# Attention of 64 tokens to 2048 raw context rows: four score tiles on 64 partitions, or two on 128

## The chip, the cores and the metric

The kernel runs on 8 cores of one Trainium2 chip, one program on all of them with different data. Nothing is exchanged between the cores. The metric is the device time of the slowest core, in microseconds (us).

## The reference

The input x is 4 batches of 128 tokens with 128 features; ctx is 4 batches of 2048 rows with 128 features. Six blocks follow one another, each added to x or kept inside its own block as shown:

```python
x = x + _L0_xattn_ref(ctx_1024, _layernorm(x), mask, ...)   # 16 heads of 64, 2048 + 128 keys
x = x + _L0_attn_ref(_layernorm(x), ...)
x = x + _L0_ffn_ref(_layernorm(x), ...)
x = x + _L1_xattn_ref(_layernorm(x), ctx_1024)
x = x + _L1_attn_ref(_layernorm(x), ...)
x = x + _L1_ffn_ref(x, ...)
```

The change touches the fourth block alone. It has one head, no weights, no mask and no scale:

```python
scores = jnp.einsum('bld,bvd->blv', hidden_states, visual_hidden_state)
probs = jax.nn.softmax(scores, axis=-1)
return jnp.einsum('blv,bvd->bld', probs, visual_hidden_state)
```

## The kernel before

Two cores share a batch. In the tail of the kernel, which holds blocks two to six, each core works on 64 tokens (R = 64). The first block, a pipeline over 68 tiles of scores, takes the first two thirds of the span; the tail runs from 170 us to the end. The tail is a chain of small steps, and every engine has its own written order of instructions with semaphores between them.

The program of each engine is written out by hand. On TensorE (PE) results go to PSUM banks in the order of the list TAIL_FILLS (line 155): `start(name)` takes the next of five banks and waits until its reader of five fills ago is done, `full(ins)` signals that the bank holds its result, and `filled(engine, name)` is the reader's wait for it. On VectorE (DVE) `link` and `done` add a semaphore to an instruction and wait for it. `keep_warm(n)` issues n matmuls of bf16 zeros into a bank that nobody reads. `turn(a, b)` issues steps of the list TURNS: transposes of the last block's weights, four to a step, that ScalarE (ACT) then copies out. They are work for a later block, put between the steps of this one.

The fourth block, in the order of its steps (names begin with x_):

- VectorE and GpSimd (POOL) normalise the 64 tokens (`norm(LN_C, ...)`, line 1421; the power is a GpSimd instruction, line 1599). TensorE transposes them (x_hT, line 795) and VectorE copies them to hT, 128 features by 64 tokens.
- Scores: four fp32 matmuls, each 64 tokens by 512 keys with all 128 features as contraction (x_s0 to x_s3, line 800). Each fills 64 partitions of a bank. `rawT` holds the context with features on partitions, columns ordered so that tile t of 128 keys lies in columns 128t to 128t+127.
- VectorE takes the negated maximum of each quarter (line 1425), and ScalarE the exponential of each quarter with its own maximum as bias, with the sum accumulated (line 1108). Four small maxima are reduced to one (line 1427), and ScalarE makes four weights from them (line 1112).
- `turned(i)`: eight transposes of 64x128 into a bank as 128x64 (line 809), for i = 0 and 1, with a `keep_warm(1)` and a wait for the exponential ahead of each four. VectorE copies x_p0 out, ScalarE x_p1.
- `quarter(tl, i)`: for each quarter four matmuls of 128 keys by 64 tokens with 128 keys by 128 features, accumulated in one 128-column part of the bank x_o. `raw` holds the context with keys on partitions. 16 matmuls in all.
- VectorE makes the four final weights (lines 1432 to 1435) and adds the four weighted parts to the tokens (lines 1439 to 1443). The next `norm` begins at once.

An fp32 matmul appears in the trace as two weight loads and two matmul records. The notation 128*64 in a row is the part of the array that the instruction uses: 128 rows by 64 columns, so it writes 64 partitions. All matmuls of `mm` have line 462.

Of the kernel before, what the change touches and what calls it, by code (L numbers as in the profile page):

```python
# [22 lines left out]
ALU = mybir.AluOpType  # L23
ACT = mybir.ActivationFunctionType
# [3 lines left out]
P = 128  # L28
# [118 lines left out]
def low_engine(n):  # L147
# [9 lines left out]
              + ["x_hT", "x_s0", "x_s1", "x_s2", "x_s3", "x_p0", "x_p1", "x_o"]  # L157
# [6 lines left out]
def build(nc, A, out):  # L164
    with ExitStack() as ctx:
# [6 lines left out]
        def sem(name):  # L172
            return ctx.enter_context(nc.semaphore(name))
# [87 lines left out]
        W0, W1, W2 = arena[:, 0:2048], arena[:, 2048:4096], arena[:, 4096:6144]  # L261

# [69 lines left out]
        signalled = ["a_q", "f_log", "g_log"] + [f"{w}{i}" for w in ("f_h", "g_h", "x_s") for i in range(4)]  # L332
# [6 lines left out]
        x_max, x_exp = sem("x_negmax"), sem("x_exp")  # L339
        x_all, x_weight = sem("x_smallest_negmax"), sem("x_quarter_weights")  # L340
# [119 lines left out]
        def _(pe):  # L460
            def mm(o, l, r, start=True, stop=True):
                return pe.matmul(o, l, r, start=start, stop=stop)  # L462
# [238 lines left out]
            def start(name):  # L701

                n = TAIL_NUMBER[name]
                if n >= TB:
                    before = TAIL_FILLS[n - TB]
                    pe.wait_ge(*(freed[before] if before in freed else (read[before], 1)))
                return bank(name)

            def full(ins):
                ins.then_inc(tail_full, 1)  # L710
# [88 lines left out]
            for i in range(4):  # L799
                full(mm(start(f"x_s{i}")[0:R, :], hT[:, 0:R], rawT[:, 512 * i:512 * i + 512]))  # L800

            def turned(i):
                tl = start(f"x_p{i}")
                for j in range(8):
                    if j % 4 == 0:
                        keep_warm(1)
                        pe.wait_ge(x_exp, 2 * i + j // 4 + 1)
                    c = P * (8 * i + j)
                    last = pe.transpose(tl[:, R * j:R * j + R], W0[0:R, c:c + P], ident[0:R, 0:R])
                full(last)  # L810

            def quarter(tl, i):

                pe.wait_ge(read[f"x_p{i // 2}"], 1)
                for t in range(4 * i, 4 * i + 4):
                    last = mm(tl[0:R, P * i:P * i + P], W1[:, R * t:R * t + R], raw[:, t, :], t % 4 == 0, t % 4 == 3)
                return last

            turned(0)
            keep_warm(2)  # L820
            turned(1)
            tl = start("x_o")
            for i in range(4):
                last = quarter(tl, i)
            full(last)

# [88 lines left out]
        def _(act):  # L915
# [189 lines left out]
            for i in range(4):  # L1105
                act.wait_ge(x_max, i + 1)
                tl = filled(act, f"x_s{i}")
                act.activation(W0[0:R, 512 * i:512 * i + 512], tl[0:R, :], ACT.Exp, bias=st[0:R, 4 + i:5 + i],
                               accum_out=st[0:R, 8 + i:9 + i]).then_inc(x_exp, 1)

            act.wait_ge(x_all, 1)
            act.activation(sc8[0:R, 1, 0:4], st[0:R, 4:8], ACT.Exp, bias=st[0:R, 0:1], scale=-1.0).then_inc(x_weight, 1)
# [24 lines left out]
        def _(dve):  # L1137
# [285 lines left out]
            for i in range(4):  # L1423
                tl = filled(dve, f"x_s{i}")
                dve.tensor_reduce(st[0:R, 4 + i:5 + i], tl[0:R, :], AX.X, ALU.max, negate=True).then_inc(x_max, 1)
            dve.wait_ge(x_max, 4)
            dve.tensor_reduce(st[0:R, 0:1], st[0:R, 4:8], AX.X, ALU.min).then_inc(x_all, 1)
            copy_out("x_p0", W1[:, 0:512], bank("x_p0")[:, :])

            dve.wait_ge(x_exp, 4)  # L1430
            dve.wait_ge(x_weight, 1)
            link(dve.tensor_tensor(sc8[0:R, 2, 0:4], sc8[0:R, 1, 0:4], st[0:R, 8:12], ALU.mult))
            link(dve.tensor_reduce(st[0:R, 1:2], sc8[0:R, 2, 0:4], AX.X, ALU.add))
            link(dve.reciprocal(st[0:R, 2:3], st[0:R, 1:2]))
            link(dve.tensor_scalar(sc8[0:R, 0, 0:4], sc8[0:R, 1, 0:4], st[0:R, 2:3], None, ALU.mult))
            tl = filled(dve, "x_o")
            y = [tl[0:R, P * i:P * i + P] for i in range(4)]
            weight = [sc8[0:R, 0, i:i + 1] for i in range(4)]
            dve.scalar_tensor_tensor(own, y[0], weight[0], own, ALU.mult, ALU.add)
            link(dve.tensor_scalar(other, y[1], weight[1], None, ALU.mult))  # L1440
            link(dve.scalar_tensor_tensor(own, y[2], weight[2], own, ALU.mult, ALU.add))
            done(dve.scalar_tensor_tensor(other, y[3], weight[3], other, ALU.mult, ALU.add), "x_o")
            link(dve.tensor_tensor(own, own, other, ALU.add))
# [80 lines left out]
        def _(pool):  # L1524
# [72 lines left out]
            for which, rows in ((LN_A, P), (LN_F, R), (LN_C, R), (LN_E, R), (LN_Z, R), (LN_Z2, R), (LN_G, R)):  # L1597
                pool.wait_ge(ln_var, which + 1)
                pool.tensor_tensor(lrs[0:rows, :], lve[0:rows, :], half[0:rows, 0:1], ALU.pow).then_inc(ln_rstd, 1)  # L1599

# [59 lines left out]
```

## Time and profile before

| what | us |
|---|---|
| median of 3 runs | 252.38 |
| lowest, highest | 252.33, 254.83 |
| the profiled execution's own time | 252.76 |
| its span on core 3, the slowest | 250.9 |
| spans of all cores | 246.2 to 250.9 |

The span is what the trace shows between the first and the last instruction of a core; the time holds a further 1.9 us around it. The trace names an instruction by its engine, its line and the buffers that it writes and reads. The tail's PSUM banks appear as ps_s and mx, the array `arena` holds W0, W1 and W2, `small` holds h and hT, `xf` holds rawT and `wkT` holds raw.

### The profile page before, as it was taken

The numbers are of one execution on the slowest core, as the hardware profiler recorded it, in microseconds if no ns is written. First come the engines' busy times: TensorE is split into PE (matmuls) and PEld (weight loads), VectorE is DVE, ScalarE is ACT, GpSimd is POOL, SyncE is SP. The second block draws the span as 40 slices with busy tenths as digits, with TensorE's granted clock in tenths as the row PEclk, the third lists the DMA queues.
The fourth block names the chain that finished last, engine by engine and source line by source line (L and its number), as shares of the span: only waits on it lengthen the run. The fifth ranks groups of instructions, "written<-read, shape, count | busy, mean of one in ns | idle before, by whom it ended". The sixth has DMA issues, their size and how long they took to land.

```text
span 250.9 us, 3926 instructions; the slowest of 8 cores (246.2 to 250.9 us)
## 1 busy us (share of the span) xinstructions
PE 227.3 (91%) x1361; PEld 164.4 (66%) x1361; DVE 185.2 (74%) x455; ACT 143.7 (57%) x264; POOL 70.0 (28%) x75
## 2 busy tenths in 40 slices
PE   7398986699999999999999989989999999779994
PEld 2277655488786887768877778855458638354394
DVE  4096879488899799999998999946435763684554
ACT  2337574987798766878667968761543152252020
POOL 4141271243744232482424653700000000000200
PEclk9769999999999999999999999999999999999999
DMA  5999704000000000001900000003000000000000
GB/s 93 282 226 238 258 0 167 4 0 0 0 3 0 3 0 3 1 0 21 321 16 1 0 3 1 0 9 87 0 3 0 3 0 1 0 0 3 0 3 5
DMA packets 6819, 11.00 MB, mean 44 GB/s; under 512 B 752, under 2 KB 4496, under 8 KB 6544
## 3 DMA queue, kind: packets, MB, share of 16 engines
q1 hardware_dynamic: 6368, 10.11, 14.6%
q10 hardware_dynamic: 432, 0.64, 0.9%
q8 instruction: 11, 0.18, 0.3%
q14 instruction: 8, 0.07, 0.1%
HBM read 10.72 MB, written 0.03 MB: 43 GB/s over the span
## 4 chain that ended last, share of the span: by engine, by line
PE 55%; DVE 25%; ACT 8%; issue 5%; DMA 4%; POOL 2%; ACTq 0%; DVEq 0%
PE mx L462 18%; PE ps_o L462 16%; PE ps_s L462 12%; DVE probl L395 5%; PE setup L462 5%; DMA arena<-in_Wq 4%; DVE junk L1246 4%; ACT probh L995 2%; DVE Qh L418 1%; POOL probl L395 1%; ACT wvo L937 1%; DVE w2q L1176 1%; ACT prob L989 1%; DVE tern L1161 1%; DVE w2q L1184 1%
## 5 line engine op out<-in xcount | busy, mean ns | idle before, releaser
L395 POOL TENSOR_TENSOR probl<-prob,probh 128x512 fp32r<-128x512 f32 x33 | 50.0, 1514 | 72.2 <-ACT probh L995 72.0
L989 ACT ACTIVATE prob<-ps_s,maskb 128x512 f32<-128x512 f32 x68 | 46.8, 689 | 9.4 <-PE ps_s L462 6.0
L995 ACT CAST probh<-prob 128x512 fp32r<-128x512 f32 x68 | 42.2, 621 | 16.1 <-PE ps_o L462 13.9
L1246 DVE CUSTOM_DVE_ANT_0 junk<-mx,maskrow 128x512 bf16<-128x512 f32 x64 | 41.2, 687 | 3.8 <-PE mx L462 3.7
L462 PE MATMUL ps_o<-warm 128*128 128x512 bf16 x124 | 34.5, 398 | 1.5 <-POOL warm L1569 1.5
L395 DVE TENSOR_TENSOR probl<-prob,probh 128x512 fp32r<-128x512 f32 x35 | 28.8, 824 | 8.0 <-ACT probh L995 7.8
L462 PE MATMUL ps_s<-Ql,xTh 128*128 128x512 f32 x68 | 27.3, 402 | 2.7 <-ACT prob L989 1.9
L462 PE MATMUL ps_o<-probl,xh 128*128 128x512 f32 x64 | 26.5, 413 | 1.0 <-DVE probl L395 0.9
L462 PE MATMUL mx<-xTh,Qh 128*128 128x512 f32 (+1 forms) x80 | 26.1, 386 | 1.2 <-DVE Ql L1239 0.9
L462 PE MATMUL ps_s<-Qh,xTl 128*128 128x512 f32 x68 | 27.0, 397 | 0.0
L462 PE MATMUL ps_s<-Qh,xTh 128*128 128x512 f32 x68 | 26.9, 395 | 0.0
L462 PE MATMUL ps_o<-probh,xl 128*128 128x512 f32 x64 | 25.2, 395 | 0.0
L462 PE MATMUL ps_o<-probh,xh 128*128 128x512 f32 x64 | 25.2, 394 | 0.0
L1599 POOL TENSOR_TENSOR lrs<-lve,half 64x1 f32<-64x1 f32 (+1 forms) x7 | 3.8, 546 | 70.7 <-DVE lve L1326 70.7
L462 PEld LDWEIGHTS ps_o<-warm 128*128 128x128 bf16 x124 | 11.2, 101 | 12.3 <-issue 3.8
L462 PEld LDWEIGHTS mx<-xTh,Qh 128*128 128x128 f32 x80 | 13.9, 188 | 5.9 <-DVE Ql L1239 1.2
L462 PEld LDWEIGHTS ps_s<-Ql,xTh 128*128 128x128 f32 x68 | 12.8, 188 | 6.9 <-issue 3.5
L462 PEld LDWEIGHTS ps_o<-probl,xh 128*128 128x128 f32 x64 | 12.0, 188 | 4.7 <-DVE probl L395 2.1
L462 PEld LDWEIGHTS ps_s<-Qh,xTh 128*128 128x128 f32 x68 | 12.8, 188 | 3.1
L462 PEld LDWEIGHTS ps_s<-Qh,xTl 128*128 128x128 f32 x68 | 12.8, 188 | 2.7
L462 PEld LDWEIGHTS ps_o<-probh,xh 128*128 128x128 f32 x64 | 12.0, 188 | 2.8
L462 PEld LDWEIGHTS ps_o<-probh,xl 128*128 128x128 f32 x64 | 12.1, 189 | 2.2
(299 smaller groups left out, 372.2 us busy)
## 6 DMA issues: line engine op xcount, KB each, us to landing
w2q<-in_w SPq DMA_DIRECT2D x1, 1152.0 KB, 14.1
arena<-in_Wkv SPq DMA_DIRECT2D x2, 512.0 KB, 10.9
xf<-in_ctx SPq DMA_DIRECT2D x2, 512.0 KB, 11.2
xf<-in_ctxT SPq DMA_DIRECT2D x1, 1024.0 KB, 4.9
wkT<-in_ctx SPq DMA_DIRECT2D x1, 1024.0 KB, 5.7
wsq<-in_squares SPq DMA_DIRECT2D x1, 648.0 KB, 10.1
prob<-in_swiglu_out SPq DMA_DIRECT2D x1, 576.0 KB, 4.6
arena<-in_Wq ACTq DMA_DIRECT2D x1, 512.0 KB, 9.9
```

The source lines that it names most:

```text
L395: eng.tensor_tensor(probl[:, n % 3, :], prob[:, n % 3, :], probh[:, n % 3, :].bitcast(F32), ALU.subtract).then_inc(s_pl[low_engine(n)], 1)
L418: return (eng.copy if k == 0 else eng.tensor_copy)(Qh[0:1, k % 2, :, v, :], low_row[:, v, :, :]).then_inc(m_high, 1)
L462: return pe.matmul(o, l, r, start=start, stop=stop)
L937: ins = act.copy(wvo[:, h0:h0 + 7:2, v, 0:P], tl[:, :].rearrange("p (j d) -> p j d", j=4))
L989: act.activation(prob[:, n % 3, :], ps_s[n % 2][:, :], ACT.Exp, bias=maskb[:, i:i + 1]).then_inc(s_exp, 1)
L995: act.copy(probh[:, n % 3, :], prob[:, n % 3, :]).then_inc(s_ph, 1)
L1161: link(dve.tensor_reduce(s2[:, 0, :], w[:, :].rearrange("p (t d) -> p t d", d=width), AX.X, ALU.add, apply_absolute_value=True))
L1176: ins = dve.tensor_tensor(a, a, s2[:, row, groups].unsqueeze(2).to_broadcast([P, n, width // n]), ALU.mult)
L1184: link(dve.tensor_scalar(w[:, :], w[:, :], MAGIC, MAGIC + 1.0, ALU.add, ALU.min))
L1246: mx_done(dve.tensor_tensor_reduce(junk[:, MX_NUMBER[step] % MXB, :], mx[:, :], maskrow[:, 512 * c:512 * c + 512], 1.0, -3.0e38, ALU.add, ...
L1599: pool.tensor_tensor(lrs[0:rows, :], lve[0:rows, :], half[0:rows, 0:1], ALU.pow).then_inc(ln_rstd, 1)
```

## The change

Keys 0 to 1023 and keys 1024 to 2047 are placed on partitions 0 to 63 and 64 to 127 of the same banks. There are two score banks in place of four, each filled by two matmuls that use columns 0 to 63 and 64 to 127 of the array. Maxima and exponentials are two of 128x512 in place of four of 64x512. Transposes are eight of 128x128 in place of sixteen of 64x128. The value product again has 16 matmuls, now alternately in the one and the other column half, with two parts of 128 columns on 128 partitions.

The two halves need a common maximum and a common sum. A new bank x_m receives the maxima of the other half through two small matmuls with columns of the identity, and VectorE takes the smaller of the negated maxima. After the value product VectorE makes the weighted sum of the two parts on 128 partitions, with the sum of exponentials as column 129, and a matmul with a stacked identity (128x64) adds both halves into a new bank x_c. The stacked identity is made by a new GpSimd instruction after the power of LN_C. The count of bank fills in the block is eight before and after. Several `keep_warm` calls move.

```diff
-              + ["x_hT", "x_s0", "x_s1", "x_s2", "x_s3", "x_p0", "x_p1", "x_o"]
+              + ["x_hT", "x_s0", "x_s1", "x_p0", "x_m", "x_p1", "x_o", "x_c"]
...
+        stack = W2[:, 0:R]
...
-            for i in range(4):
-                full(mm(start(f"x_s{i}")[0:R, :], hT[:, 0:R], rawT[:, 512 * i:512 * i + 512]))
+            for i in range(2):
+                tl = start(f"x_s{i}")
+                for half_of_keys in range(2):
+                    c = CTX // 2 * half_of_keys + 512 * i
+                    last = mm(tl[R * half_of_keys:R * half_of_keys + R, :], hT[:, 0:R], rawT[:, c:c + 512])
+                full(last)
 
             def turned(i):
                 tl = start(f"x_p{i}")
-                for j in range(8):
-                    if j % 4 == 0:
-                        keep_warm(1)
-                        pe.wait_ge(x_exp, 2 * i + j // 4 + 1)
-                    c = P * (8 * i + j)
-                    last = pe.transpose(tl[:, R * j:R * j + R], W0[0:R, c:c + P], ident[0:R, 0:R])
+                pe.wait_ge(x_exp, i + 1)
+                for j in range(4):
+                    c = 512 * i + P * j
+                    last = pe.transpose(tl[:, P * j:P * j + P], W0[:, c:c + P], ident)
                 full(last)
 
-            def quarter(tl, i):
-
-                pe.wait_ge(read[f"x_p{i // 2}"], 1)
-                for t in range(4 * i, 4 * i + 4):
-                    last = mm(tl[0:R, P * i:P * i + P], W1[:, R * t:R * t + R], raw[:, t, :], t % 4 == 0, t % 4 == 3)
+            def both_halves(tl, i):
+
+                pe.wait_ge(read[f"x_p{i}"], 1)
+                for j in range(4):
+                    for half_of_keys in range(2):
+                        r, c = R * half_of_keys, 512 * i + P * j + R * half_of_keys
+                        last = mm(tl[r:r + R, P * i:P * i + P], W1[:, c:c + R], raw[:, CT // 2 * half_of_keys + 4 * i + j, :], j == 0, j == 3)
                 return last
 
+            keep_warm(2)
             turned(0)
-            keep_warm(2)
+            pe.wait_ge(x_max, 2)
+            tl = start("x_m")
+            for half_of_keys in range(2):
+                r, other_half = R * half_of_keys, R * (1 - half_of_keys)
+                last = mm(tl[r:r + R, 0:2], ident[:, other_half:other_half + R], st[:, 4:6])
+            full(last)
+            keep_warm(1)
             turned(1)
+            keep_warm(1)
             tl = start("x_o")
-            for i in range(4):
-                last = quarter(tl, i)
+            for i in range(2):
+                last = both_halves(tl, i)
             full(last)
+            keep_warm(4)
+            pe.wait_ge(read["x_o"], 1)
+            pe.wait_ge(c_stack, 1)
+            full(mm(start("x_c")[0:R, 0:P + 1], stack, W1[:, 1024:1024 + P + 1]))
...
-            for i in range(4):
+            for i in range(2):
                 act.wait_ge(x_max, i + 1)
                 tl = filled(act, f"x_s{i}")
-                act.activation(W0[0:R, 512 * i:512 * i + 512], tl[0:R, :], ACT.Exp, bias=st[0:R, 4 + i:5 + i],
-                               accum_out=st[0:R, 8 + i:9 + i]).then_inc(x_exp, 1)
+                act.activation(W0[:, 512 * i:512 * i + 512], tl[:, :], ACT.Exp, bias=st[:, 4 + i:5 + i],
+                               accum_out=st[:, 8 + i:9 + i]).then_inc(x_exp, 1)
 
             act.wait_ge(x_all, 1)
-            act.activation(sc8[0:R, 1, 0:4], st[0:R, 4:8], ACT.Exp, bias=st[0:R, 0:1], scale=-1.0).then_inc(x_weight, 1)
+            act.activation(sc8[:, 1, 0:2], st[:, 4:6], ACT.Exp, bias=st[:, 0:1], scale=-1.0).then_inc(x_weight, 1)
             tl = filled(act, "x_p1")
             act.copy(W1[:, 512:1024], tl[:, :]).then_inc(read["x_p1"], 1)
...
-            for i in range(4):
+            for i in range(2):
                 tl = filled(dve, f"x_s{i}")
-                dve.tensor_reduce(st[0:R, 4 + i:5 + i], tl[0:R, :], AX.X, ALU.max, negate=True).then_inc(x_max, 1)
-            dve.wait_ge(x_max, 4)
-            dve.tensor_reduce(st[0:R, 0:1], st[0:R, 4:8], AX.X, ALU.min).then_inc(x_all, 1)
+                dve.tensor_reduce(st[:, 4 + i:5 + i], tl[:, :], AX.X, ALU.max, negate=True).then_inc(x_max, 1)
             copy_out("x_p0", W1[:, 0:512], bank("x_p0")[:, :])
-
-            dve.wait_ge(x_exp, 4)
+            tl = filled(dve, "x_m")
+            done(dve.tensor_tensor(st[:, 6:8], tl[:, 0:2], st[:, 4:6], ALU.min), "x_m")
+            dve.tensor_reduce(st[:, 0:1], st[:, 6:8], AX.X, ALU.min).then_inc(x_all, 1)
+
+            dve.wait_ge(x_exp, 2)
             dve.wait_ge(x_weight, 1)
-            link(dve.tensor_tensor(sc8[0:R, 2, 0:4], sc8[0:R, 1, 0:4], st[0:R, 8:12], ALU.mult))
-            link(dve.tensor_reduce(st[0:R, 1:2], sc8[0:R, 2, 0:4], AX.X, ALU.add))
-            link(dve.reciprocal(st[0:R, 2:3], st[0:R, 1:2]))
-            link(dve.tensor_scalar(sc8[0:R, 0, 0:4], sc8[0:R, 1, 0:4], st[0:R, 2:3], None, ALU.mult))
+            link(dve.tensor_tensor(sc8[:, 2, 0:2], sc8[:, 1, 0:2], st[:, 8:10], ALU.mult))
+            link(dve.tensor_reduce(W1[:, 1024 + P:1024 + P + 1], sc8[:, 2, 0:2], AX.X, ALU.add))
             tl = filled(dve, "x_o")
-            y = [tl[0:R, P * i:P * i + P] for i in range(4)]
-            weight = [sc8[0:R, 0, i:i + 1] for i in range(4)]
-            dve.scalar_tensor_tensor(own, y[0], weight[0], own, ALU.mult, ALU.add)
-            link(dve.tensor_scalar(other, y[1], weight[1], None, ALU.mult))
-            link(dve.scalar_tensor_tensor(own, y[2], weight[2], own, ALU.mult, ALU.add))
-            done(dve.scalar_tensor_tensor(other, y[3], weight[3], other, ALU.mult, ALU.add), "x_o")
-            link(dve.tensor_tensor(own, own, other, ALU.add))
+            both = W1[:, 1024:1024 + P]
+            link(dve.tensor_scalar(both, tl[:, 0:P], sc8[:, 1, 0:1], None, ALU.mult))
+            done(dve.scalar_tensor_tensor(both, tl[:, P:2 * P], sc8[:, 1, 1:2], both, ALU.mult, ALU.add), "x_o")
+            tl = filled(dve, "x_c")
+            link(dve.reciprocal(st[0:R, 2:3], tl[0:R, P:P + 1]))
+            done(dve.scalar_tensor_tensor(own, tl[0:R, 0:P], st[0:R, 2:3], own, ALU.mult, ALU.add), "x_c")
...
+                if which == LN_C:
+                    pool.tensor_tensor(stack, ident[:, 0:R], ident[:, R:P], ALU.add).then_inc(c_stack, 1)
```

## Rows read from the trace of the kernel before

**Rows 1.** The page: the chain that ended last, its shares by engine.

```profile
PE 55%; DVE 25%; ACT 8%; issue 5%; DMA 4%; POOL 2%; ACTq 0%; DVEq 0%
```

**Rows 2.** Stretch of core 3: start:end, busy (x) of PE, PEld, DVE, ACT, POOL, clock, DMA.

```profile
205.00:211.00 6.00, 6.00 (x51) 4.73 (x49) 1.70 (x7) 1.68 (x6) 0.00 (x0) 1.00 0.01 1
```

**Rows 3.** The chain that ended last, at the value product: start us, us, what.

```profile
207.74 3.65 PE mx L462 x32
```

**Rows 4.** Timeline, scores and first transposes: start us, us, engine, line [idle before <-releaser].

```profile
200.38 0.23 DVE L1332 COPY small<-mx 128x64 f32<-128x64 f32 x1 [0.36 <-PE mx L795]
...
200.81 1.93 PE L462 MATMUL mx<-xf,small 128*64 128x512 f32 x4
...
201.99 1.47 DVE L1425 TENSOR_REDUCE st<-mx 64x1 f32<-64x512 f32 x2 [1.38 <-PE mx L462]
...
202.71 0.68 ACT L1108 ACTIVATE arena<-mx,st 64x512 f32<-64x512 f32 x1 [2.93 <-DVE st L1425]
...
203.30 0.19 ACT L1108 ACTIVATION_READ_ACCUMULATOR arena<-mx,st 64x1 f32 x1
...
204.50 0.68 DVE L1425 TENSOR_REDUCE st<-ps_s 64x1 f32<-64x512 f32 x1 [0.17 <-PE ps_s L462]
...
204.71 0.46 PE L809 MATMUL mx<-con,arena 64*128 64x64 f32 x4
```

**Rows 5.** The same timeline, small steps and the copy of x_p1.

```profile
205.43 0.46 PE L809 MATMUL mx<-con,arena 64*128 64x64 f32 x4
...
205.90 0.28 ACT L1112 ACTIVATE sc<-st 64x4 f32<-64x4 f32 x1
...
206.84 0.15 DVE L1433 TENSOR_REDUCE st<-sc 64x1 f32<-64x4 f32 x1
...
207.03 0.15 DVE L1434 RECIPROCAL st<-st 64x1 f32<-64x1 f32 x1
...
207.78 0.59 ACT L1114 COPY arena<-mx 128x512 f32<-128x512 f32 x1 [1.60 <-PE mx L809]
```

**Rows 6.** The same timeline, from the weighted sums to the next block.

```profile
211.31 0.66 PE L514 MATMUL setup<-con,w1q 128*128 128x128 f32 x4
211.49 0.34 DVE L1439 SCALAR_TENSOR_TENSOR xs<-mx,sc,xs 64x128 f32<-64x128 f32 x1 [4.05 <-PE mx L462]
...
212.89 0.81 PE L462 MATMUL ps_o<-warm 128*128 128x512 bf16 x3
...
213.20 0.29 DVE L1324 BATCH_NORM_STATS2 lst<-xs 64x6 f32<-64x128 f32 x1
...
214.92 0.28 PE L833 MATMUL ps_s<-con,small 64*128 64x64 f32 x1 [1.22 <-DVE small L1328]
```

**Rows 7.** Timeline of matmuls in column parts of the array, with their readers.

```profile
182.85 0.43 PE L462 MATMUL ps_s<-arena,v 128*32 128x64 f32 x16 [0.34 <-ACT arena L1085]
...
183.35 0.42 DVE L1332 COPY arena<-ps_s 128x256 f32<-128x256 f32 x1 [1.21 <-PE ps_s L462]
...
227.51 0.63 PE L462 MATMUL mx<-arena,vk 128*32 128x128 f32 x8 [0.22 <-DVE arena L1332]
...
228.26 0.71 DVE L1489 STREAM_TRANSPOSE arena<-mx 64x512 f32<-64x512 f32 x1 [0.80 <-PE mx L462]
```

**Rows 8.** Timeline of operations on 128 partitions in other blocks, with readers.

```profile
221.07 1.38 DVE L1475 TENSOR_REDUCE s<-mx 128x4 f32<-128x512 f32 x2
...
226.07 0.66 PE L863 MATMUL ps_s<-con,arena 128*128 128x128 f32 x4 [0.67 <-DVE arena L1484]
...
226.77 0.69 DVE L1332 COPY arena<-ps_s 128x512 f32<-128x512 f32 x1 [0.75 <-PE ps_s L863]
```

**Rows 9.** Timeline of the product with w_proj in block two, with its reader.

```profile
186.21 0.43 PE L462 MATMUL mx<-wsq,small 128*64 128x128 f32 x2
...
186.75 0.28 DVE L1389 TENSOR_TENSOR xs<-mx,xs 64x128 f32<-64x128 f32 x1 [0.68 <-PE mx L462]
```

**Rows 10.** GpSimd's groups by form: line, op, shapes, count, busy us, mean ns.

```profile
L1551 POOL TENSOR_TENSOR xl<-xf,xh 128x128 fp32r<-128x128 f32 x1 | 0.5, 457 | 5.9 <-ACT xh L980 5.9
```

More of the change, by code:

```diff
@@ L330, in build @@
         tail_full = sem("tail_full")
-        signalled = ["a_q", "f_log", "g_log"] + [f"{w}{i}" for w in ("f_h", "g_h", "x_s") for i in range(4)]
+        signalled = ["a_q", "f_log", "g_log", "x_s0", "x_s1"] + [f"{w}{i}" for w in ("f_h", "g_h") for i in range(4)]
         read = {name: sem(f"{name}_read") for name in TAIL_FILLS if name not in signalled}
@@ L339, in build @@
         x_max, x_exp = sem("x_negmax"), sem("x_exp")
+        c_stack = sem("stacked_identity_ready")
         x_all, x_weight = sem("x_smallest_negmax"), sem("x_quarter_weights")
```

## The prediction

> **What bounds the kernel now.** I read the page's chain first: 55% of the span is TensorE, 25% VectorE [rows 1]. Then the timeline of block four. All eight cores show the same distances between its steps, and the slowest core differs from the others by what came before the block. So core 3 stands for all. The block runs from TensorE's first score matmul at 200.81 to the next norm's first instruction at 213.20, 12.39 us [rows 4, 6]. The reader is to see that TensorE hardly idles in it: the stretch 205 to 211 has it 6.00 of 6.00 us busy at a granted clock of 1.00, the 2.4 GHz level [rows 2], and the chain runs through the 32 records of the value product for 3.65 us [rows 3]. ScalarE and VectorE have time left. What bounds the block is the number of matmul records in a row, not their readers.
>
> **The change, part by part.** I follow core 3's clock from 200.81, which the change doesn't move: the copy of hT before it ends at 200.61 either way [rows 4].
>
> *Do two column halves run side by side?* The scores and the value product have the same count of records as before (8 and 32), so everything hangs on this. The trace has two cases. The 16 records of the second half of block two's value product lie in four column parts, 64 columns streamed; VectorE reads 0.50 us after their start. The last 8 records of block five's alternate between two parts, 128 columns streamed; their reader starts after 0.75 us [rows 7]. Without overlap a 128-column record takes 3.65/32 = 0.114 us [rows 3], so 8 would need 0.91 plus the fixed tail. That tail is 0.27: four transposes of 128 columns at about 0.107 are 0.43, and the reader starts 0.70 after their start [rows 8]. 0.75 - 0.27 = 0.48, about four slots of 0.11 for eight records: two at a time. The four-part case gives 0.50 - 0.27 = 0.23 for 16 records of half the length, four at a time. I take full overlap with a 0.05 offset. No row has parts 64 columns wide or 512 columns streamed side by side; the bounds are full overlap and none.
>
> *Scores.* One 512-column fp32 matmul lasts about 0.86: four of them fill 200.81 to about 204.2, with readers at 201.99 and 204.50 [rows 4]. Two banks, each by two matmuls side by side: x_s0 is readable at 202.04 (the 201.99 of one matmul plus 0.05), x_s1 0.86 later, at 202.90, where before the last was readable at 204.50. A reduction of 128x512 costs 0.69, as one of 64x512 does (1.38 for two against 0.68) [rows 4, 8]; exponentials likewise, by the same reading. Maxima end at 202.72 and 203.58. An exponential with its accumulator read takes 0.78 (202.71 to 203.49) [rows 4]: they end at 203.54 and 204.41. The wait for the first is covered by two warm matmuls only in part; TensorE idles some 0.4 there, which is in the sum.
>
> *Transposes.* Sixteen of 64 columns, four for 0.46, become eight of 128 columns, four for 0.66, readable after 0.70 [rows 4, 5, 8]. First group: start 203.61, readable 204.31, copied by VectorE for 0.69 until 205.00. TensorE issues x_m at 204.04 (0.25 for four tiny records; below zero it can't be, and above I bound it by the 0.43 of one 128-column matmul [rows 9]) and a warm matmul. Two groups with one warm matmul between start 0.72 apart (204.71, 205.43) [rows 4, 5]; with that and x_m I get 204.70 for the second group, the exponential having been ready at 204.41. It is readable at 205.40.
>
> *Common maximum.* VectorE comes to x_m after its copy, at 205.04: two small instructions, 0.19 apart and 0.15 long [rows 5], until 205.40. ScalarE has the weights exponential (0.28) ahead of the copy of x_p1, so the copy waits for it: 205.70, plus 0.59 [rows 5], done 206.29. This is a new serial piece: x_p1 is ready at 205.40 and gets copied 0.3 late.
>
> *Value product.* The first half may start at 205.42 (0.72 after the second group), x_p0 being there since 205.00, and ends its issue about 206.3. The second starts at 206.40. Sixteen records two at a time: 0.75 for eight [rows 7], plus four slots of 0.11: readable at 207.59. Before it was 211.49 [rows 6]: 3.9 us gained.
>
> *Weighted sum and joining.* On both sides there are large VectorE operations behind this. Before, five until 213.20, 1.71 [rows 6]. Now two of 0.34 with semaphores, done 208.35; the matmul x_c, started 208.42, read 0.54 to 0.55 after its start as the product with w_proj is (one more column here) [rows 9]; a reciprocal 0.19 with its semaphore; the last scaled addition 0.38. Norm starts at 209.54. That is 1.95, 0.24 more than before. Four warm matmuls ahead of x_c take 4 x 0.22 from 207.28, until 208.15, and lie under the two VectorE operations with 0.2 to spare; without that cover they would show one for one.
>
> *GpSimd.* One addition of 128x64. A 128x128 one took 0.46 [rows 10]; its result is needed 8 us later. It starts beside VectorE's normalisation just before 200.1. Least cost 0, most 0.46 if VectorE has to wait it out; I take 0, as VectorE's instruction is issued at the same semaphore and the copy after it reads PSUM at 200.38 [rows 4].
>
> *What is late next.* TensorE's filling behind the block (two weight-transposing steps, six warm matmuls) began at 211.31, 1.89 before the norm, and left 1.22 idle [rows 6]. Now it begins about 208.7, 0.84 before the norm: 1.05 of the 1.22 is used up. It stays hidden by 0.2 to 0.4, because the last warm matmul's 0.2 of modelled tail need not be waited for. So the gain can't much exceed 4.0 us.
>
> Sum: 213.20 - 209.54 = 3.66 us. The profiled execution took 252.76, so 249.1; it stood 0.4 above the median of 252.38, so the median becomes **248.7**. After the block all distances are relative and move along.
>
> *A rule weighed.* The readers in rows 7 came at 0.75 and 0.50, which I read as free overlap. The Trainium skill (TensorE: Matmul & The Clock Gate, Step-by-step: what each phase is for) says that matmuls stay in program order and only weight loads are pulled ahead. By that rule the first rival below is the forecast; the four-part case speaks against it, the two-part case lies between.
>
> **The rivals.**
>
> *In order.* The two records of one fp32 matmul use the same columns, so the second waits for the first, and the other half can start only beside the second. Eight score records then take five slots of 0.43 in place of four, and each part of the value product nine in place of eight. x_s0 and x_s1 come 0.43 later, the product 0.11: the gain is 3.1, time 249.3. For the two-part row this gives 5 x 0.107 + 0.27 = 0.80 against a measured 0.75; for the four-part row nine slots of 0.053 + 0.27 = 0.75 against 0.50.
>
> *No overlap for wide halves.* x_s1 is readable at 204.55 like the last one before, the maximum ends 205.2, the exponential 206.0, the second transposes start 206.1, the first half of the product 206.8, and 32 records in a row with the tail end at 210.65. With 1.95 behind, the norm starts at 212.6: gain 0.6, time 251.8. Where only the scores fail to overlap, the product's second part starts about 207.6 and the gain is 2.4, time 250.0. For it: no row has 64-wide parts. Against it: both rows have overlap with each part's own moving data.
>
> *A price for each change of half.* 19 neighbouring matmuls change halves (15 in the product, 3 in the scores, 1 in x_m). If the array empties at each, the price is the tail beyond streaming, 0.33 - 0.107, about 0.22 each: 4.2 us on top of no overlap. Gain 0.6 - 4.2: 3.6 slower, 256.0. It decides from 0.03 us a change on. Rows 7 speak strongly against it: 8 changing records read after 0.75.
>
> **How the numbers follow.** Forecast 0.62; in order 0.16; no or half overlap 0.16; price for changes 0.06. The likeliest case gives 248.7. The fastest end is the cap of 4.0 (248.4) with 0.2% of scatter, 247.9. Upward I go past 249.3, the GpSimd bound and the half-overlap case, to 250.9, which leaves out most of no overlap and the slower rival. Faster by over 1%, about what a measurement of this kernel can tell, means below 249.86: 0.62 + 0.16 and a little of the third, 0.79. Within 1%: 0.15. Slower: 0.06.
>
> **What would show it.** In the changed profile: the second score bank's maximum starts 2.1 us after the first score matmul (0.43 more if in order, 3.7 without overlap); exponentials of 128x512 at 0.69; the 16 records of a product part in about 0.9 us with the reader 1.19 after the start; from the first score matmul to the next norm 8.7 us, where it was 12.4; a granted clock of 1.00 in the block; TensorE's idle before the next token transpose down from 1.22 to about 0.2, and not zero. The prediction is wrong if that distance is over 9.9 us, or if TensorE's filling and not VectorE's norm releases the next block.

## The result and the profile after

The changed kernel took 250.41 us (median of 4 runs, 249.4 to 250.78), the kernel before in its 4 runs 252.88 (252.33 to 254.83). The ratio of the runs is 0.987, with a 95% interval of 0.983 to 0.990: 1.0 to 1.7% faster, or 2.4 to 4.3 us. The two medians alone differ by 2.47 us, the lower end of that. The forecast was 248.7 with a range of 247.9 to 250.9.

Whole runs scatter by more than the tenths in question, so I read the block itself. From the first score matmul to the next norm's first instruction it took 12.39 us before [rows 4, 6]. In the changed kernel it is 8.93 on core 1, the slowest, and 8.93 to 8.94 on the others: 3.46 us gained where 3.66 were forecast. I call this length the distance. The text calls the 16 matmuls (32 records) of exponentials by context rows the product. The timeline of the changed kernel on core 1, where it starts at 202.28 (start us, us, engine, line, [idle before <-releaser]):

```profile
202.28 1.94 PE L464 MATMUL mx<-xf,small 128*64 128x512 f32 x8
...
203.47 1.48 DVE L1443 TENSOR_REDUCE st<-mx 128x1 f32<-128x512 f32 x2 [1.40 <-PE mx L464]
...
204.20 0.69 ACT L1126 ACTIVATE arena<-mx,st 128x512 f32<-128x512 f32 x1 [2.96 <-DVE st L1443]
...
205.12 0.63 PE L813 MATMUL ps_s<-con,arena 128*128 128x128 f32 x4 [0.37 <-ACT arena L1126]
205.57 0.20 ACT L1126 ACTIVATION_READ_ACCUMULATOR arena<-mx,st 128x1 f32 x1
...
205.68 0.28 PE L464 MATMUL ps_s<-st,con 128*64 128x2 f32 x4
205.79 0.69 DVE L1350 COPY arena<-ps_s 128x512 f32<-128x512 f32 x1 [0.83 <-PE ps_s L813]
...
206.12 0.60 PE L813 MATMUL mx<-con,arena 128*128 128x128 f32 x4
...
206.71 0.15 DVE L1447 TENSOR_REDUCE st<-st 128x1 f32<-128x2 f32 x1
...
206.87 1.97 PE L464 MATMUL mx<-wkT,arena 128*64 128x128 f32 x32
206.90 0.30 ACT L1130 ACTIVATE sc<-st 128x2 f32<-128x2 f32 x1 [1.13 <-DVE st L1447]
207.10 0.57 ACT L1132 COPY arena<-mx 128x512 f32<-128x512 f32 x1
...
209.31 0.35 DVE L1455 TENSOR_SCALAR arena<-mx,sc 128x128 f32<-128x128 f32 x1 [1.66 <-PE mx L464]
209.69 0.35 DVE L1456 SCALAR_TENSOR_TENSOR arena<-mx,sc,arena 128x128 f32<-128x128 f32 x1
...
210.10 0.43 PE L464 MATMUL mx<-arena 128*64 128x129 f32 x2 [0.30 <-DVE arena L1456]
...
210.64 0.16 DVE L1458 RECIPROCAL st<-mx 64x1 f32<-64x1 f32 x1 [0.59 <-PE mx L464]
...
211.21 0.28 DVE L1342 BATCH_NORM_STATS2 lst<-xs 64x6 f32<-64x128 f32 x1
...
212.04 0.81 PE L464 MATMUL ps_o<-warm 128*128 128x512 bf16 x3
...
212.93 0.27 PE L851 MATMUL ps_s<-con,small 64*128 64x64 f32 x1
```

The reader is to see four things. The eight score records take 1.94 us in place of 1.93 for the first four and 1.88 for the rest, and the first maximum starts 1.19 after their start, where it started 1.18 after a single matmul's [rows 4]; the second starts at 1.98. The reductions and exponentials of 128x512 take 0.69, as those of 64x512 did. The 32 records of the value product take 1.97 in place of 3.71, and the second part has no gap in it: the copy of x_p1 ends at 207.67, just as the first part's 16 records are through. And VectorE starts on the product at 209.31, 2.44 after its start, though the last record ends at 208.84 by the trace, which models the ends of matmuls.

That last gap stands in the chain too (start us, us, what). "Issue" is time in which the engine waits for nothing that the trace shows:

```profile
206.94 1.92 PE mx L464 x32
208.86 0.03 issue
208.91 0.40 issue
209.31 0.36 DVE arena L1455
```

The 0.40 is new. The same place of the chain in the kernel before, on core 3:

```profile
211.40 0.03 issue
211.42 0.02 DVEq L409
211.44 0.04 issue
211.49 0.34 DVE xs L1439
```

The clock in the block is unchanged at 1.00 (stretch of core 1: busy PE, PEld, DVE, ACT, POOL, clock, DMA):

```profile
202.00:212.00 10.00, 9.33 (x75) 5.24 (x74) 4.58 (x15) 2.92 (x7) 0.04 (x1) 1.00 0.00 1
```

What the block doesn't explain of the totals lies ahead of it. On the slowest core it began at 200.81 before and at 202.28 now; over all cores it begins between 196.1 and 200.8 before, and between 195.7 and 202.3 now. From the norm to the end of the span both have 37.7 us (213.20 to 250.9, 211.21 to 248.9). So this pair of profiled spans differs by only 2.0 us, 3.46 less 1.47 of a later beginning; the block's gain is whole.

### The profile page after: what moved, and what is told of

Read it like the earlier page. It is cut to its first block, busy times and chain, and to the rows that moved or that the text cites. A ratio compares the mean times of both kernels' runs of the same rounds, so it can differ in the third digit from the quotient of the medians.

```text
span 248.9 us, 3923 instructions; the slowest of 8 cores (242.3 to 248.9 us)
## 1 busy us (share of the span) xinstructions
PE 226.3 (91%) x1361; PEld 164.0 (66%) x1361; DVE 183.3 (74%) x451; ACT 142.8 (57%) x260; POOL 70.2 (28%) x76
## 4 chain that ended last, share of the span: by engine, by line
PE 54%; DVE 25%; ACT 8%; issue 5%; DMA 4%; POOL 2%; ACTq 0%; DVEq 0%
PE mx L464 18%; PE ps_o L464 16%; PE ps_s L464 12%; DVE probl L397 5%; PE setup L464 5%; DMA arena<-in_Wq 4%; DVE junk L1264 4%; ACT probh L1013 2%; DVE Qh L420 1%; POOL probl L397 1%; ACT wvo L955 1%; DVE w2q L1194 1%; ACT prob L1007 1%; DVE tern L1179 1%; DVE w2q L1202 1%
## 5 line engine op out<-in xcount | busy, mean ns | idle before, releaser
L464 PE MATMUL ps_o<-warm 128*128 128x512 bf16 x126 | 35.0, 398 | 1.5 <-POOL warm L1585 1.5
L464 PE MATMUL ps_s<-Ql,xTh 128*128 128x512 f32 x68 | 27.8, 409 | 2.7 <-ACT prob L1007 1.9
```

## The experiments

All are edits of the changed kernel. The distance agrees within 0.02 us on all eight cores of each, so a tenth of a us is far outside its scatter. Most were run once, and their totals scatter by more than the effects; total times are used only where a ratio is given. "Product starts" is counted from the first score matmul, "product to reader" from the product's first record to VectorE's first instruction on it.

| kernel | product starts | product to reader | distance |
|---|---|---|---|
| before | 6.86 | 3.82 | 12.39 |
| changed | 4.59 | 2.44 | 8.93 |
| scores fenced | 6.88 | 2.44 | 11.22 |
| scores in one half | 6.11 | 2.44 | 10.45 |
| product fenced | 4.59 | 8.01 | 14.51 |
| product in one half | 4.59 | 4.17 | 10.66 |
| half after half | 4.59 | 3.03 | 9.52 |
| part computed twice | 4.59 | 3.31 | 9.80 |
| no accumulation | 4.59 | 2.44 | 8.93 |
| both copies first | 5.49 | 2.43 | 9.82 |
| no warm matmuls | 4.35 | 2.66 | 8.91 |
| two more on VectorE, behind the small sum | 4.59 | 2.02 | 8.57 |
| two more on VectorE, ahead of the small product | 4.59 | 2.09 | 8.58 |
| maxima first, two more | 4.48 | 2.01 | 8.46 |

**Is the overlap real, and what is it worth?** First a fence, a matmul of 8 columns on the full array, between the four score matmuls (three fences) and between the 16 value matmuls (15):

```diff
+            def fence():
+                mm(ps_o[:, 0:8], warm[:, 0:P], warm[:, 0:8])
```

Scores: 

> The changed kernel with a matmul of 8 columns on the full array (bf16 zeros) between the four score matmuls, so that no two of them can be in the array together. The distance from the first score matmul to the next norm's first instruction (8.93 us in the changed kernel) is what counts. Theory, the two column halves run side by side: without it the second bank is readable 1.7 us later, the second transposes start about 1.35 later, and the distance grows to 10.2 to 10.5 us. Rival, the halves never overlapped and the gain came from fewer and wider exponentials and transposes: 8.9 to 9.2 us, the fences' own price. In between, in order with only the second record beside the other half: 9.8 to 10.1 us.

Product: 

> The changed kernel with the same 8-column matmul on the full array between all 16 matmuls of the value product. Theory, the halves overlap in the product: its first record to its reader (2.44 us in the changed kernel) becomes 32 x 0.11 + 0.33 = 3.9 us and more, 15 fences at 0.03 to 0.1 each on top: 4.3 to 5.4 us, the distance 10.8 to 11.9 us. Rival, no overlap there: 2.9 to 3.9 us for the product (the fences alone), distance at most 10.4 us.

The distances were 11.22 and 14.51, both above every case named, and the fenced product took 8.01 to its reader where at most 5.4 was expected. Taking the overlap away costs time, but a fence isn't free, so these two alone don't size it. The next two take the overlap away without a fence, by putting all matmuls into the lower column half (the upper 1024 keys then don't count in the result):

```diff
-                    last = mm(tl[R * half_of_keys:R * half_of_keys + R, :], hT[:, 0:R], rawT[:, c:c + 512])
+                    last = mm(tl[0:R, :], hT[:, 0:R], rawT[:, c:c + 512])
```

Scores: 

> The changed kernel with all four score matmuls in the lower column half, so that the upper 64 partitions of the two score banks hold old values and the upper half of the keys is left out; same count and sizes, no fences. Theory, full overlap is worth 1.71 us there: the first maximum starts 0.86 later, everything behind the second bank 1.7 later, distance 10.5 to 10.7 us. Rival, in order with only a partial overlap now: the distance grows by 1.3 us or less.

```diff
-                for j in range(4):
-                    for half_of_keys in range(2):
+                for half_of_keys in range(2):
+                    for j in range(4):
...
-                        last = mm(tl[r:r + R, P * i:P * i + P], W1[:, c:c + R], ...
+                        last = mm(tl[0:R, P * i + 2 * r * 2:P * i + 2 * r * 2 + P], W1[:, c:c + R], ...
```

Product: 

> The changed kernel with all 16 value matmuls in the lower column half of the array, the sums of the upper keys going to other columns of the bank and being left out of the result; same count and sizes, no fences. Theory, overlap of the halves is what the product gained: it takes 32 x 0.109 + 0.33 = 3.8 us as before the change, distance 10.3 us. Rival, some of the 1.4 us came from other things (other addresses, fewer waits): under 3.6 us.

The product in one half took 4.17 us and the distance was 10.66, where 3.8 and 10.3 were expected: the 32 records took their 3.71, but the reader started late as in the changed kernel, which is taken up below. The scores in one half gave 10.45, just under the expected 10.5. On core 0 the eight records took 3.65 us and the second maximum lost 0.96 waiting:

```profile
199.91 3.65 PE L464 MATMUL mx<-xf,small 128*64 128x512 f32 x8
201.94 0.69 DVE L1443 TENSOR_REDUCE st<-mx 128x1 f32<-128x512 f32 x1 [2.24 <-PE mx L464]
...
203.59 0.69 DVE L1443 TENSOR_REDUCE st<-mx 128x1 f32<-128x512 f32 x1 [0.96 <-PE mx L464]
```

Overlap in the scores is worth 10.45 - 8.93 = 1.52 us and in the product 10.66 - 8.93 = 1.73 us. Together 3.25 of the 3.46, if the two simply add, which no single run tried. The 0.2 us that are left are the balance of all the rest: fewer and wider exponentials and transposes, the joining steps, and the late reader. No run takes these apart, except for the late reader.

The fence's own price comes from the same pairs. The first maximum started 2.29 after the first score matmul with one fence between the first two matmuls, and 2.04 with the scores in one half and no fence: about 0.26. The product's start moved by 6.88 - 6.11 = 0.77 for three, 0.26 each; the product by 8.01 - 4.17 = 3.84 for 15, 0.26 each. In the timeline of the fenced product (core 3), two records and a fence of 8 columns follow at 0.47 to 0.48 us, where two records alone take 2 x 0.109 = 0.22:

```profile
205.12 0.18 PE L464 MATMUL ps_o<-warm 128*128 128x8 bf16 x1
...
205.24 0.43 PE L464 MATMUL mx<-wkT,arena 128*64 128x128 f32 x2
...
205.60 0.18 PE L464 MATMUL ps_o<-warm 128*128 128x8 bf16 x1
...
205.71 0.43 PE L464 MATMUL mx<-wkT,arena 128*64 128x128 f32 x2
```

So going from a column half to the full array and back, the 8 columns of the fence included, costs 0.26 us. Going from half to half costs nothing: the pairs of records start 0.109 apart, as single records in one half do. The Trainium skill (TensorEngine Tiling (Array Packing), Key Properties) says that changing the tiling mode, not just the tile, drains the engine; these numbers agree.

**Does the order matter?** The loops over j and halves were exchanged, each half keeping its own partitions.

> The changed kernel with the order of the value product changed: in each part first the four matmuls of one column half, then the four of the other, in place of alternating. Theory A, each column half takes its matmuls from a queue that looks past the other half's: the product stays at 2.4 to 2.6 us, the distance 8.9 to 9.1 us. Rival B, matmuls start strictly in the written order, so that the alternation is what makes the overlap: three of four groups of eight records run alone, the product takes about 3.2 to 3.8 us, the distance 9.7 to 10.3 us.

```profile
204.17 2.33 PEld L464 LDWEIGHTS mx<-wkT,arena 128*64 128x64 f32 x32 [0.32 <-issue]
204.17 2.57 PE L464 MATMUL mx<-wkT,arena 128*64 128x128 f32 x32
```

2.57 us for the records (core 3), between the 1.97 of the alternating order and the 3.71 of one half; the distance was 9.52. Neither theory as written. In the starts of the single records, the first four stand alone, 0.11 apart after the first; then a second stream begins 0.49 us behind the product's start, beside the fifth of the first half's eight records, and the last four stand alone again. So one half did start ahead of the other's last matmul, but not before the other had come to its fifth record. The alternation is part of the gain, 0.59 us of it.

**Why is the reader late?** The signals of TensorE to the readers are in the trace as semaphore updates. The product's comes 1.99 us after its first record; VectorE's first instruction on it starts 0.45 after the signal. At the other waits of the same form in the tail, where VectorE has nothing else to finish, it is 0.09, also in the kernel before after 4 us of idling. Three guesses were tried. Computing the second part twice (`for i in (0, 1, 1):`):

> The changed kernel with the second part of the value product (16 records) computed twice, the second time over the first. The product takes 2.44 us from its first record to its reader, where 16 pairs at 0.11 and a tail of 0.27 give 2.03. Theory A, the pairs take longer than two records side by side should, about 0.136 us each, because loading 64 columns of weights shows partly: the extra part adds 1.05 to 1.15 us, distance 10.0 to 10.1 us. Theory B, the pace is 0.11 and the rest is a fixed tail at the end: it adds 0.86 to 0.92 us, distance 9.8 us.

The product to reader grew to 3.31, by 0.87 us: 0.109 for each of 8 pairs. The pace is that of one stream per half, and the rest is fixed: theory B. Starting a new sum in every matmul (`True, True` in place of `j == 0, j == 3`; only the last 128 keys of every 512 count):

> The changed kernel with every matmul of the value product starting its own sum, so that only the last 128 keys of each group of 512 count; the count, sizes and order of matmuls stay. The pace was 0.109 us a pair, so 16 pairs and a tail of 0.27 would be 2.02; the product takes 2.44, a fixed 0.42 more. Theory A, adding into the same bank from two column halves costs this: the product takes 2.0 to 2.1 us. Theory B, it comes from elsewhere: 2.4 to 2.5 us.

2.44: it is not accumulation. Waiting for both copies first:

```diff
             tl = start("x_o")
+            pe.wait_ge(read["x_p1"], 1)
```

> The changed kernel with the wait for both copies (x_p0 and x_p1) ahead of the first value matmul, so that no wait stands in the middle. Theory, the fixed 0.42 us of the product comes from the wait for x_p1 between its parts: the product starts 0.85 us later (x_p1 is copied 5.4 us after the first score matmul) and takes 2.0 to 2.1 us, distance 9.3 to 9.5 us. Rival, it belongs to the stream of halves itself: 2.4 to 2.5 us, distance 9.75 to 9.85 us.

The product took 2.43 and the distance was 9.82: the rival, in that the wait between the parts isn't the cause. The one-half product shows the same surplus, 4.17 against 3.82 for as many records before the change, so it isn't the halves either. That left VectorE. Among the 8 KB transfers of the instruction queue are three that come when 187, 316 and 444 or 445 of VectorE's records have begun, about 128 apart. The queue has other transfers and doesn't name the engine that it loads; that these three are VectorE's is inferred from the spacing. From 205 to 212 us on core 1 there is one, and nothing else (queue, kind: packets, MB, share):

```profile
q14 instruction: 1, 0.01, 0.3%
```

It begins at 209.94, 0.6 us after the late instruction, so the instruction doesn't wait for it. But the two go together: in the ten kernels of the table in which the reader is late (all but the one before and those with two more), it begins 0.64 to 0.96 us after the reader's start on all cores, wherever the experiment has moved the reader. In the other four it begins before TensorE's signal, and the reader isn't late.

In the kernel before, record 444 is L1435, and a wait of 4 us follows it. In the changed kernel record 443 is the wait for the product, and 444 is the late instruction, L1455. So two memsets of an unread column were put in, first behind L1452:

```diff
             link(dve.tensor_reduce(W1[:, 1024 + P:1024 + P + 1], sc8[:, 2, 0:2], AX.X, ALU.add))
+            for i in range(2):
+                dve.memset(sc8[:, 3, i:i + 1], 0.0)
```

> The changed kernel with two one-column memsets on VectorE, of a column that nobody reads any more, behind the small sum L1452 and ahead of VectorE's wait for the value product. In every run so far TensorE's signal for the value product comes 1.98 us after the product's first record, and VectorE's next instruction starts 0.45 after the signal, where it is 0.09 at every other such wait of the tail. Rival, the late start belongs to reading what two column halves wrote, or to this instruction: 2.44 and 8.93 us or a little more. Against the kernel before: ratio about 0.985.

The product took 2.02 and the distance was 8.57: two instructions more, 0.36 us less. Its ratio to the kernel before is 0.983, 0.977 to 0.990, not distinct from the changed kernel's. But here the separate wait record had gone too. So they were put ahead of the small product, where the wait stays in its form:

> As the kernel with two more memsets, but they stand ahead of the small product L1451, so that VectorE's wait for the value product keeps its own record and its place just behind L1452, as in the changed kernel; only the position in the program is two further. Theory, the late start is a change of instruction block just behind a wait: it goes, the reader starts 0.09 us after TensorE's signal, product to reader 2.05 to 2.1 us, distance 8.55 to 8.65 us. Rival, the two memsets cured it only because they took the separate wait record away: 0.45 us after the signal, 2.44 us, distance 8.93 to 9.0 us.

```
record of VectorE, start us after TensorE's signal, core 0
changed:  443 EVENT_SEMAPHORE 0.026   444 TENSOR_SCALAR 0.447
ahead:    445 EVENT_SEMAPHORE 0.028   446 TENSOR_SCALAR 0.097
```

2.09 and 8.58: the theory. The late start goes with the place in VectorE's program, and not with the data or with the form of the wait. The delay has moved to the new record 444, the small sum, which lies under the value product (VectorE on core 4):

```profile
207.84 0.16 DVE L1453 TENSOR_TENSOR sc<-sc,st 128x2 f32<-128x2 f32 x1
...
208.24 0.15 DVE L1454 TENSOR_REDUCE arena<-sc 128x1 f32<-128x2 f32 x1 [0.23 <-DVE sc L1453]
```

What makes the delay is less sure than where it falls. Record 444 itself starts without delay in the kernel before (0.04 idle) and with the memsets behind the small sum (0.02), and in the last kernel of the table the reader is record 444 and isn't late; there the transfer comes 1.4 us before it. So the count of records is a rough guide, as the program may hold instructions that leave no record, and the transfer is the better one.

**Do the warm matmuls cost anything?** All eight between the scores and x_c were taken out.

> The changed kernel without any of its eight warm matmuls between the scores and x_c; nothing else changed. Theory, the four ahead of x_c lie under VectorE's two weighted sums and the first two under the wait for the exponential, so only the two around the second transposes are on TensorE's path: the product starts 0.2 to 0.35 earlier (4.25 to 4.4 us), but its second part still needs the copy of x_p1 (5.4), so the distance falls by 0.1 to 0.35 to 8.6 to 8.85 us. The granted clock stays 1.00. Rival, TensorE's idle time lets the clock fall: distance over 9.3 us.

The product started at 4.35, as expected, but took 2.66, and the distance was 8.91, a gain of 0.02 where at least 0.1 was expected: its second part now waits for the copy of x_p1, which ends 5.38 after the first score matmul, where it ended at 5.39 with them. The granted clock of the block stayed at 1.00 on all cores. In this run the warm matmuls of the block cost 0.02 us, and the clock didn't need them.

**A better order.** x_m first on TensorE and VectorE, no warm matmuls around the transposes, and the two memsets. TensorE's part (the list of fills and VectorE's order change with it):

```diff
-            keep_warm(2)
-            turned(0)
             pe.wait_ge(x_max, 2)
             tl = start("x_m")
...
             full(last)
-            keep_warm(1)
+            turned(0)
             turned(1)
-            keep_warm(1)
```

> As the kernel with two more memsets, and x_m (the exchange of maxima) goes ahead of the first transposes on TensorE and ahead of the copy of x_p0 on VectorE, and the four warm matmuls around the two groups of transposes are dropped. What binds the product's start should then be the copy of x_p0 (about 4.25 to 4.4 us after the first score matmul, where the product started at 4.59). Theory: distance 8.25 to 8.4 us, granted clock 1.00 in the block, ratio to the kernel before about 0.984. Rival: without the warm matmuls the clock falls in or behind the block and the time rises above the other kernel's, distance over 9 us.

8.46 us, a little outside the expected 8.25 to 8.4. The product started at 4.48, because x_m now pushes the first transposes back and with them the copy that the product waits for (core 0, first score matmul at 197.85; the last line shows the product as far as the window went):

```profile
200.59 0.28 PE L464 MATMUL ps_s<-st,con 128*64 128x2 f32 x4 [0.79 <-DVE st L1440]
200.80 0.66 PE L813 MATMUL ps_s<-con,arena 128*128 128x128 f32 x4
...
201.49 0.69 DVE L1347 COPY arena<-ps_s 128x512 f32<-128x512 f32 x1 [0.23 <-PE ps_s L813]
...
202.33 1.42 PE L464 MATMUL mx<-wkT,arena 128*64 128x128 f32 x22 [0.21 <-DVE arena L1347]
```

The transposes start 2.95 after the first score matmul, where they started 2.84. The clock stayed at 1.00, so the rival didn't come. This is the shortest block of all, 0.47 us below the changed kernel's; the total, 0.986 of the kernel before (0.979 to 0.993), can't show that. It is a better block, not a shown better time.

## Why the prediction was right or wrong

- *Sign and size.* Faster by over 1% was forecast at 0.79. The ratio is 0.987, but the forecast set its mark at 249.86 us, and the median of 250.41 lies above it; against 252.88 it is 1.0% less. So by its own mark "within 1%" came out, to which it gave 0.15, while by the ratio it is just over 1%. The block gained 3.46 for a forecast 3.66. The median lies inside the range but 1.7 above the point (a range 3 us wide says little about the block): 0.2 of that is the block, 0.5 is that the median of the kernel before rose from 252.38 to 252.88 with a fourth run, and about 1.0 is left for what lies ahead of the block, where the two kernels' code is the same, and for scatter.
- *What bounds the block.* Right: 3.25 of the 3.46 us, if the two parts add, came from records that no longer stand in a row.
- *Side by side.* Right, and for 512 columns and halves of 64 too, which no row before showed. First maximum 1.19 after the first score matmul (forecast 1.23), second 1.98 (forecast 2.1), product's pair 0.109 (forecast 0.11). The in-order rival wanted the first maximum at 1.66. In the product the first two records start 0.01 apart and the next two 0.16 later, so the other half's first record starts beside the first and not beside the second. The rule it came from, program order with only weight loads pulled ahead (the Trainium skill, TensorE: Matmul & The Clock Gate, Step-by-step: what each phase is for), isn't what a second record and the other half's first do here; the measurement decides. But with the order half after half the product lost 0.59 us, so how far one half passes the other is limited.
- *No overlap.* The one-half kernels put overlap at 3.25 us; the rival had it at 3.06, between 3.66 and 0.6. Its price was about right, its condition absent.
- *A price for each change of half.* Zero between halves. There is a price for another change: 0.26 us to the full array and back, near the 0.22 that I had taken for an emptying array.
- *Second transposes.* The 204.70 for their start doesn't follow from the terms beside it (203.61, 0.72 and 0.25 add up to 204.58). They started 3.84 after the first score matmul, for a forecast 3.89.
- *Common maximum and the copy of x_p1.* Ready 5.39 after the scores, forecast 5.48. I had the product's second part wait 0.1 for it; it didn't, the first part being just through. Without warm matmuls it does.
- *The step that failed* is the product's readable time. I took 1.19 from the second part's start and no delay at the reader. TensorE's signal came at 6.58 and VectorE started at 7.03 (forecast 6.78), 0.45 behind the signal in place of 0.09. The delay goes with the place in VectorE's program, where the transfer of instructions falls. That term, 0.36 us, was not in the sum. Without it the distance is 8.57 to 8.58, below the forecast 8.73: the other terms were 0.16 too long together, and by luck that hid almost half of the missing one.
- *Weighted sum and joining.* 1.90, forecast 1.95.
- *GpSimd.* The addition took 0.31, beside VectorE's normalisation, which kept its 0.34 and its place: 0, as taken.
- *What is late next.* TensorE's filling ended at 212.85, 0.08 before the next block's transpose, which still waited for VectorE. I had said 0.2 to 0.4 of cover. It is thinner, but it held: 0.08 to 0.09 in all the edits too, from a distance of 8.46 to one of 14.51, as the filling follows x_c.

## What to carry to other kernels

Where outputs have 64 partitions, put independent halves of the work in the two column halves and alternate between them matmul by matmul: the records came at twice the pace for fp32 here, at 128 and at 512 streamed columns. Don't put anything on the full array between them. When a reader starts later after its signal than other readers of the same engine do, look for a transfer of instructions just behind its start before you look for a reason in the data. Here two idle instructions earlier in the program moved the delay to where it was covered.

## What the runs showed of the hardware

- At the place in VectorE's program where an 8 KB instruction transfer falls, some 128 records from the last, an instruction directly behind a wait started 0.36 us late, and a small one behind another small one 0.2 late (0.23 idle in place of 0.04). Nothing was visible where the transfer came while the engine stood in a wait. It came at the same record on all cores of a kernel. That the change to a new block of instructions makes the delay is inferred from this; how the loading works wasn't tried.
- Two column halves 64 wide run fully side by side when they alternate, but in the order half after half the other half's first record waited for the fifth of eight (0.49 us), and the product took 2.57 us against 1.97.
- From a column half to the full array and back, with a matmul of 8 columns there, costs 0.26 us; three measurements agree within 0.01.
- In the kernel without the eight warm matmuls TensorE was busy for 7.70 of the 10 us around the block (core 0), and the granted clock stayed at 1.00:

```profile
200.00:210.00 10.00, 7.70 (x67) 4.70 (x64) 4.56 (x15) 3.26 (x8) 0.54 (x1) 1.00 0.00 1
```
